# The attention periods of an RWKV and mixture-of-experts block issued in a new order, with waits inside each step

### Which function is being tuned?

```python
shifted = jnp.pad(x, ((0, 0), (1, 0), (0, 0)))[:, :-1]
xk = x * time_mix_k + shifted * (1 - time_mix_k)      # xv, xr alike
k, v, r = (jnp.einsum('btc,dc->btd', a, W) for a, W in ((xk, Wk), (xv, Wv), (xr, Wr)))
def step(carry, kv_t):                                # over time
    num, den, mx = carry
    kt, vt = kv_t
    mo = jnp.maximum(mx, kt + u)
    e1, e2 = jnp.exp(mx - mo), jnp.exp(kt + u - mo)
    out = (e1 * num + e2 * vt) / (e1 * den + e2)
    ms = jnp.maximum(mx + w, kt)
    e1s, e2s = jnp.exp(mx + w - ms), jnp.exp(kt - ms)
    return ((e1s * num + e2s * vt, e1s * den + e2s, ms), out)
attn = jnp.einsum('btd,cd->btc', jax.nn.sigmoid(r) * rwkv(k, v), Wo)
...
x = x + layernorm(attn(layernorm(x)))
x = x + layernorm(ffn(layernorm(x)))     # shared network + routed experts
```

### What does the change do?

The arithmetic and the instructions stay. All helpers of the attention periods become steps for one row, chunk or unit, each of which carries all its waits and does nothing for a tile that does not exist; the lists of `period` are written anew. The parts:

- TensorE waits for single banks: `output`, `project_r`, `project_v` and `project` wait for a bank's readers just before the first product into it. In the last period the first h transpose stands behind `output`, the others behind it. The order is otherwise the old one.
- ScalarE: `exps` falls into `above`, `below`, `exp_both`, `room`, `boost`; `recip` into `recip_log`, `recip_exp`. `seed(tau + 1, 0)` now precedes `recip_log(tau, 2)` and the squares of x1; three rows of these precede `above(tau + 1, 0)`, the fourth follows the sigmoids, and `room`, `boost` follow that. `xnT_read` precedes `exp_both(tau, 3)`.
- VectorE: the product E2 * v is a step of its own behind the denominator's scan, which no longer waits for v or for `boost`. The row statistics of layer norm 1 are spread between the first unit's steps.
- The squares of x1 get their own junk row `x1_junk` (bf16, 1 KB a partition), and the waits that kept x1's and y's squares apart go.
- POOL: the scale of layer norm 1 stands behind `add_prev(tau, 0)`.

The core of the diff:

```diff
+        x1_junk = sb("x1_junk", [P, C], BF16)
...
+            def project_v(tau, ck):
+                ...
                 pe.wait_ge(S["v_lo_ready"], CK * (tau - 1) + ck + 2)
                 for d in range(CK):
+                    if ck == 0:
+                        pe.wait_ge(S["k_ready"], 4 * tau + d + 1)
+                    mm = split_product(even, wv_hi, wv_lo, v_high(tau, ck), low(VJ, ck), ck, d)
                 mm.then_inc(S["mix_used"], 1)
...
+            def output(tau, ck):
+                ...
                 pe.wait_ge(S["rw_ready"], 4 * tau + ck + 1)
                 for s in range(ST):
+                    if ck == 0:
+                        if has(tau, 1):
+                            pe.wait_ge(S["r_ready"], 4 * (tau + 1) + s + 1)
+                        else:
+                            pe.wait_ge(S["y_ready"], 4 * (tau - 1) + s + 1)
...
+            def x1_square(tau, s):
+                ...
                 act.wait_ge(S["x1_summed"], 16 * (tau + 1))
                 if not first(tau):
                     act.wait_ge(S["ln3_rstd"], 3 * tau)
-                act.wait_ge(S["y_squared"], ST * (tau + 1))
...
+            def e_times_v(tau, c):
+                dve.wait_ge(S["v_ready"], u + 1)
+                dve.wait_ge(S["lifted"], 3 * u + 3)
+                dve.wait_ge(S["exped"], u + 1)
...
+            def den_scan(tau, c):
+                dve.wait_ge(S["seeded"], u + 1)
+                dve.wait_ge(S["exped"], u + 1)
...
```

More of the change, by code:

```diff
@@ L563, in table_add, with turn @@
                 mm.then_inc(S["tabled"], 1)
-            def transposes(bank, tau, *chunks):
+            def turn(tau, c):
+                if not has(tau, 0):
+                    return
                 pe.wait_ge(S["xn_ready"], ST * (tau + 1))
[L568 to L573, removed]
@@ L639, in period @@
[L639 to L654, removed]
@@ L655, in period @@
[L655 to L666, removed]
+                output(tau - 1, 0)
@@ new lines, in period @@
+                v_round(tau + 1, 0)
+                if has(tau, 0): ln3_row(tau - 2, 0)
+                if has(tau, 0): ln3_row(tau - 2, 1)
+                if first(tau): ffn_round(1)
+                if has(tau, 0): ln3_row(tau - 2, 2)
+                above(tau, 1)
+                below(tau, 1)
+                carry_over(tau, 0)
+                exp_both(tau, 1)
+                room(tau, 1)
+                if has(tau, 0): ln3_row(tau - 2, 3)
+                boost(tau, 1)
+                v_round(tau + 1, 1)
@@ new lines, in period @@
+                v_round(tau + 1, 2)
+                if last(tau): ffn_round(0)
+                seed(tau, 2)
+                recip_log(tau, 0)
+                if last(tau): h_copy(even[:, 0, :], 0, 0)
+                ln1_row(tau + 2, 0)
+                ln1_row(tau + 2, 1)
+                ln1_row(tau + 2, 2)
+                k_read(even, tau + 1, 0)
+                k_read(even, tau + 1, 1)
+                ln1_row(tau + 2, 3)
+                k_read(even, tau + 1, 2)
+                k_read(even, tau + 1, 3)
@@ new lines, in period @@
+                room(tau, 3)
+                boost(tau, 3)
+                seed(tau + 1, 0)
+                if last(tau): h_hi(0, 0)
+                recip_log(tau, 2)
+                recip_exp(tau, 2)
+                if last(tau): first_scores()
+                if has(tau, 0): x1_square(tau - 1, 0)
+                if has(tau, 0): x1_square(tau - 1, 1)
+                if has(tau, 0): x1_square(tau - 1, 2)
+                if last(tau): h_hi(0, 1)
+                above(tau + 1, 0)
+                below(tau + 1, 0)
@@ new lines, in period @@
+                recip_times_num(tau, 1)
+                r_rest(tau + 1, 2)
+                refined(tau, 1)
+                diff(tau + 2, 0)
+                diff(tau + 2, 1)
+                r_rest(tau + 1, 3)
+                mix(tau + 2, KJ, 0)
+                den_scan(tau, 3)
+                e_times_v(tau, 3)
+                r_times_v(tau, 3)
+                num_scan(tau, 3)
+                gap_scan(tau + 1, 0)
+                gap_taken(tau + 1, 0)
+                if behind_all(tau): group_experts(0)
@@ L1913, in _ @@
+                if first(tau): ffn_rest(1, 0, 1)
+                refined(tau, 2)
+                num_gated(tau, 3)
+                if last(tau): group_tops(0, 0, 1)
+                mix(tau + 2, KJ, 3)
             periods(dve, period)
```

690 lines of the change are left out of this document (384 added, 306 removed).

### What did one profiled run look like?

The page is one execution under the profiler, slowest core; times in us unless marked ns, Lnnn a source line. Parts: engine busy times, 40 slices in busy tenths (PEclk is TensorE's granted clock), DMA queues, the critical chain, the costliest instruction groups (busy, mean ns, idle before and its releaser), DMA issues.

```text
span 1248.3 us, 16083 instructions
## 1 busy us (share of the span) xinstructions
PE 1117.1 (89%) x5320; PEld 832.2 (67%) x5320; DVE 838.5 (67%) x1951; ACT 750.2 (60%) x1279; POOL 331.8 (27%) x295
## 2 busy tenths in 40 slices
PE   5969989899989967899999889999998998999893
PEld 3546646473646544488888778888887886878761
DVE  4798988888798877689887944454444444444384
ACT  2666979698888888653332245565565555546353
POOL 2021121212222121200000034433434443344355
PEclk9989999899999977899999999999999999999996
DMA  8412364453635266676363069979888987887798
GB/s 320 175 34 67 56 158 71 138 101 102 140 76 105 68 142 157 151 218 241 139 208 111 5 213 244 256 239 257 247 231 263 245 240 235 220 243 185 186 317 329
DMA packets 87972, 222.52 MB, mean 178 GB/s; under 512 B 10704, under 2 KB 10832, under 8 KB 85072
## 3 DMA queue, kind: packets, MB, share of 16 engines
q1 hardware_dynamic: 59424, 156.98, 35.8%
q0 software_dynamic: 28464, 64.50, 28.0%
HBM read 145.93 MB, written 59.28 MB: 164 GB/s over the span
## 4 chain that ended last, share of the span: by engine, by line
PE 28%; DMA 18%; DVE 6%; issue 3%; ACT 2%; POOL 1%; POOLq 0%; SPq 0%; DVEq 0%; ACTq 0%
DMA ysh<-k_sb,mixf 13%; PE bank L734 5%; PE bank L709 3%; PE bank L711 2%; PE bank L710 2%; PE bank L691 2%; PE bank L692 2%; PE bank L693 2%; DMA xnd<-ysh 2%; DMA xnd<-h,mixf 1%; PE bank L537 1%; PE bank L723 1%; PE bank L749 1%; PE bank L751 1%; PE bank L750 1%
## 5 line engine op out<-in xcount | busy, mean ns | idle before, releaser
L1387 POOL DMA_INDIRECT ysh<-k_sb,mixf x64 | 115.7, 1807 | 202.3 <-DMA ysh<-k_sb,mixf 115.3
L598 PE MATMUL bank<-mix_ring,weights 128*128 128x512 f32 x288 | 133.5, 617 | 19.4 <-DVE mix_ring L1489 19.4
L605 PE MATMUL bank<-weights,rw 128*128 128x512 f32 x256 | 118.8, 620 | 13.8 <-ACT sr L863 11.4
L1133 ACT ACTIVATE k_sb<-bank 128x512 f32<-128x512 f32 x64 | 38.2, 597 | 140.5 <-PE bank L693 140.5
L598 PEld LDWEIGHTS bank<-mix_ring,weights 128*128 128x128 f32 x288 | 56.3, 198 | 91.1 <-issue 67.4
L1363 POOL DMA_INDIRECT xres<-h,mixf x48 | 54.1, 1127 | 221.7 <-DVE mixf L1928 210.4
L1942 DVE TENSOR_TENSOR run_max<-run_max 128x256 f32<-128x256 f32 x64 | 27.3, 426 | 118.9 <-ACT e_split L1169 118.9
L1327 POOL DMA_DIRECT2D wkv<-recur x31 | 38.0, 1225 | 254.5 <-DVE recur L1554 254.5
L691 PE MATMUL bank<-h_high,ffn_w 128*128 128x512 f32 x256 | 102.7, 401 | 2.7 <-ACT k_sb L1133 2.7
L605 PEld LDWEIGHTS bank<-weights,rw 128*128 128x128 f32 x256 | 50.9, 200 | 78.5 <-issue 63.5
L709 PE MATMUL bank<-ffn_w,s_split 128*128 128x512 f32 x256 | 101.9, 398 | 0.1
(11 more groups left out here) (253 smaller groups left out, 2737.4 us busy)
## 6 DMA issues: line engine op xcount, KB each, us to landing
wkv<-in_w SPq DMA_DIRECT2D x96, 512.0 KB, 5.1
state<-in_w SPq DMA_DIRECT2D x32, 512.0 KB, 4.7
wkv<-recur POOLq DMA_DIRECT2D x31, 512.0 KB, 5.3
h<-xres SPq DMA_DIRECT2D x8, 1024.0 KB, 4.2
xin<-h SPq DMA_DIRECT2D x8, 1024.0 KB, 6.3
xin<-in_x SPq DMA_DIRECT2D x7, 1024.0 KB, 9.3
xres<-in_x POOLq DMA_DIRECT2D x7, 1024.0 KB, 11.7
x<-xres SPq DMA_DIRECT2D x7, 1024.0 KB, 4.5
```

Source lines behind the costliest of these rows:

```text
L598: mm = pe.matmul(bank[:, d, :], W(j)[:, ck, d * P:(d + 1) * P], mix_slot(4 * j + ck), start=(ck == 0), stop=(ck == CK - 1))
L605: mm = pe.matmul(bank[:, s, :], rw[:, ck, s * P:(s + 1) * P], W(3)[:, ck, :], start=(ck == 0), stop=(ck == CK - 1))
L1387: pool.indirect_dma_start(t["ysh"], bass.IndirectOffsetOnAxis(ap=scatter_token[:, e % IB:e % IB + 1], axis=0), e_out[q], None, compute_op= ...
```

### What were the times without the change?

| what | us |
|---|---|
| median of 3 runs | 1244.07 |
| lowest, highest | 1239.03, 1246.96 |
| the profiled execution | 1250.05 |
| its span in the trace | 1248.3 |
| TensorE busy in the span | 1117.1 |
| VectorE busy | 838.5 |
| ScalarE busy | 750.2 |

### What was expected?

TensorE, busy 1117.1 of 1248.3 us, was taken as fullest, with engines waiting on each other in attention. Savings 7 + 19 + 8 = 34 us from the median 1244.07 gave 1210, range 1197 to 1231.

### Faster or slower?

Faster: a run takes 3.7% less time than it did.

| | before | after |
|---|---|---|
| median, us | 1245.51 (4 runs, 1239.03 to 1255.22) | 1200.36 (4 runs, 1194.67 to 1203.53) |
| the profiled execution | 1250.05, span 1248.3 | 1200.21, span 1198.4 |

The ratio is 0.9626, 95% interval 0.9552 to 0.97: 45 us less, where 34 were forecast. The time lies in the range and at the lower edge of the forecast's own range.

What follows compares the result with a forecast made beforehand.

Steps and rivals of the forecast that it cites:

- B: Five attention periods, tile 2's v to tile 7's: earlier seed and mixes shorten each to 54.0 us, saving 19 us.
- leftovers: Five attention periods: handover waits expected still to reach TensorE, on top of its 52.3 us of work, making 54.0.
- Rival 2: Attention periods: VectorE becomes the bound, a period takes 56.3 us, total 1233; chance 0.14 together with an indifferent order.
- hand-placed steady period: One attention period laid out by hand from measured durations: the first mix for k comes over 5 us early.
- Rival 1: Attention periods: the first mix waits for VectorE's handovers and is not early, saving only 4 us there, total 1225; chance 0.20.
- A: Period 0, up to tile 2's v: earlier row statistics start tile 1's v at about 77.0, saving 7 us, bounds 3 and 9.
- The 5.8: Period 0: the saving if the remaining 4 us wait keeps the slow-clock stretch, instead of 7 us.
- C: The attention tail after tile 7's r: shorter waits save 8 us (11 placed), bounds 0 and 13.
- the chain of units (7, 1) to (7, 3): Attention tail: gains about 5 us with ffn_round(0) and one ln3 row out of the exponentials' way, loses 2.4.
- Rival 3: Attention periods: a late residual DMA holds den_scan and output; landing at 24 us after issue gives 1257; chance 0.06.
- About 4 us of slack: Attention periods: sigmoids begin 5 to 7 us after r ends, output wants them at 10.3, so the residual may slip.

Runs made afterwards that it cites:

- e4: Kernel after, with ScalarE's seed put back behind the third square of x1 and the four xnT_read behind unit 3's exponentials: 1207.40 us (1 run).
- e5: Kernel after, with VectorE's list of the periods in the order of before: 1235.43 us, ratio to before 0.9953.
- e6: Kernel after, with ScalarE's list of the periods in the order of before: 1250.20 us, ratio to before 1.0068.
- e8: Kernel after, with tile 2's row statistics back in one block behind the mixes of period 0: 1204.96 us (1 run).
- e12: Kernel after, with e11's edit, and SP holding the first load of h until unit (6, 3)'s sums are added: 1191.99 us, ratio to before 0.9613.
- e11: Kernel after, with h_copy(2) and h_copy(3) of the last period moved ahead of recip_log(tau, 1) on ScalarE: 1197.96 us, ratio to before 0.9637.
- e10: Kernel after, with eight powers on POOL before each add of the residual but the last, delaying it: 1250.48 us (1 run).
- e9: Kernel after, with four powers on POOL before each add of the residual but the last, delaying it: 1223.83 us (1 run).

### Why was the prediction right, and where its sizes were off?

**The mechanism of B, right; its size, wrong by 14 us.** 19 were forecast, bounds 4 and 27; 32.8 came, outside the bounds. The step that failed is the sentence "TensorE was busy for 52.3, which I take as a period's work", with the 1.7 of leftovers added to it. A period's work is 51.25. The window that gave 52.34 was 55 us wide for a period of 54.46, from 372.76 to 427.22; over that stretch alone it is
```profile
372.76:427.22 54.46, 51.91 (x177) 31.61 (x177) 48.07 (x68) 47.07 (x86) 9.81 (x10) 1.00 0.47 101
```
and 0.66 us of those 51.91 are more than the distance from start to start of the same matmuls without waits (51.25): beside a wait busy time counts too much, as in e4. That is 5 x 1.05 = 5.3 of the 13.8 us. The other 8.5 are the leftovers, which were 0. By the trace before, the 32.8 are 21.6 us of TensorE's idle time and 11.3 of busy time beyond 256.24, of which the half clock is a part (11.4 us of busy time lay in it). The reading "no engine has 10% to spare" holds only against TensorE's 53.5 us; of the 289 VectorE idled 42, or 15%. I had VectorE at 49.3 of 52.3 and could not believe that no handover reached TensorE; it is at 248.68 of 256.24, 97%, and none does. Rival 2 (VectorE the bound) falls with that. The hand-placed steady period had it right, with its lead of over 5 us for the first mix: it stood 4.9 us ahead. I had the plan and discounted it by feeling. e5 and e6 show why a discount was not absurd: an order that is off on one engine loses 23 or 37 us by just these handovers.

**Rival 1** (the mix still stalls) had TensorE waiting up to 2.6 us a period; the trace has none.

**A: 7 forecast, 7.7 measured.** v of tile 1 starts at 76.77, forecast 77.0. By e8 the statistics are 3.1 of its 6.0. On the clock, window of the kernel after, to be read beside the earlier trace rows:
```profile
76.10:82.90 6.80, 6.13 (x15) 4.81 (x16) 6.80 (x11) 6.08 (x13) 1.28 (x1) 0.50 0.45 77
```
The clock fell 0.7 us before the end of the 3.34 us of idle time and stood at 1.2 GHz, half, for 6.8 us. So of v's matmuls 6.1 us lay in the slow stretch, where it had been 5.6 before: it stayed. This agrees with the throttled state as the default that activity releases (the Trainium skill, TensorE: Matmul & The Clock Gate, "What's actually happening"). The 5.8 that I gave by it was too low: from tile 1's v to tile 2's it was 55.36 and is 53.72, 1.6 less, which does not come from that stretch; what gives the 1.6 was not isolated.

**C: 8 forecast, from r's end to `up` 5.6 measured (65.6 to 59.9), with v and r themselves 6.9.** The waits for `r_read` fell a little further than placed (4.65 and 1.05, not 6.4), and these 5.7 us are as much as all of C gained. The step that failed is the gain in the chain of units (7, 1) to (7, 3): the adds of sums meet the first load of h, which the text named as the reason for taking 8 instead of 11, and weighed too lightly. VectorE stands 6.09 us for one add, ScalarE 2.0 for a later one at 443, and `h_copy` behind it stretches TensorE's wait to 11.24. With the load held back (e12 against e11) VectorE's wait falls from 6.64 to 2.04 and the tail is 5.6 us shorter, which confirms that meeting as the cause.

**Rival 3: its numbers hold, its event did not come.** "About 4 us of slack" is 2.2 to 4.2, and "each us beyond the slack costs one us in six periods" is what e10 shows. The squares began 12.5 us later there, in the mean, and the time was 1250; the rival put 1257 to 12.3 us (by its own terms, 1210 + 6 x 8.3, it is 1260). Its "nothing near that stands in the trace" is too sure: in e11's trace the adds came late enough by themselves to cost 1.3 us. TensorE's waits are not the whole price: in e10 they are 35.3 of the 47.7 us by which the periods grew, and the same matmuls kept TensorE busy for 268.63 us instead of 256.24. The clock, at 0.94, is most of this: 20.8 us of the busy time lay at half clock, which would make about 10 of the 12.4 (an estimate: half of 20.8).

**The stage behind**, forecast as unchanged, is 2.5 us shorter in this pair of traces, within the 722 to 732 that all of them show. The spans differ by 49.9 us and the medians by 45, since the profiled execution of before lay 4.5 us above its median. So there is some luck in the total: the 47.4 us that A, B and C gained in the traces, taken from the 1244.07 of the forecast, give 1196.7, just below the range's 1197.

What stays open: how much of B each of the other moves brings, beside `seed` and `xnT_read` with their 11.7. The runs show that the remaining 21 us need both lists, not which steps. POOL's own move (the scale of layer norm 1 behind `add_prev`) was not tried alone.

### What carries over to other kernels?

Take a stage's work from the distance start to start in a stretch without waits, not from busy time, and where a hand-placed schedule has leads longer than any handover, believe it down to that work. An order on one in-order engine is only good with the order of its partner: putting one list back lost 23 or 37 us where both together had brought 33. A transfer whose landing is waited for can be slowed by a prefetch that starts beside it (10.0 against 6.0 us here); look for prefetches that could start some us later before reordering the engines.

### What did the runs show of the hardware?

- With three engines coupled by semaphores, TensorE ran five periods of 51.25 us without a gap while VectorE was busy 97% of the time.
- Twelve met waits more or less in a period of 51.25 us changed nothing (256.06 and 256.24 for five).
- Waits cost more than the idle time that the trace shows: 8.5 us of idle time cost 11.7 at full clock (e4), 13.2 us 22.1 at a mean granted clock of 0.98 (e9), 35.3 us 47.7 at 0.94 (e10).
- An accumulating add of 512 KB took 5.2 us in the median of the kernel; one issued beside a 1 MB load took 10.0 us, and 6.0 with that load held back (e12).
